# Six-piece image transform with softmax units at the ends of products, and two feed-forward operations on GpSimd

## The chip, the cores and the metric

The kernel runs on the 8 cores of one Trainium2 chip, one image of the batch on each core, with no traffic between cores. The time of a run is device microseconds (us) of the slowest core. PE is TensorE (matrix products and transposes), DVE is VectorE, ACT is ScalarE, POOL is GpSimd, SP is the queue that issues the DMAs.

## The reference, cut to what matters

```python
# layer 0: convolution that makes attention logits, for 3 heads of 32 channels
x = x + conv_attn(group_norm(x))       # x: 8 x 96 x 56 x 56
#   qk = [q*scale ; k]                 1x1 products of the normalised image, 64 channels per head
#   logits = conv7x7(qk, w_dm) + b     49 logits per pixel and head
#   attn = softmax(logits, over 49);   out = sum over the 7x7 window of v * attn;   then w_proj
# layer 1 on tokens t (3136 x 96 per image)
t = t + linear_attention(layer_norm(t))            # 6 heads, no softmax
t = t + ffn(layer_norm(t))
#   ffn: xq = fp8(z);  h = f16(W1q @ xq);  h = relu(f16(h + b1q))      384 hidden units = 3 x 128
#        y = f16(W2q @ fp8(h));  y = f16(y + b2q)                      W1q, W2q, b1q, b2q are fp8 values
```

## The kernel before, in words

Every engine runs its own instruction stream in order. `order()` writes one list of stage names, and `run` lets each engine go through this list and issue its part of each stage; an engine that has no function for a stage skips it. Waits between engines are semaphores inside the functions. So where a stage stands in `order()` decides what is queued behind it on each engine that has a part of it.

**The convolution.** For each of three heads `h`, the 7x7 convolution is done as seven products `k` (named ZERO, HALF, TWO, MTWO, ONE, MONE, INF) between transformed images and transformed weights. A product is 24 matmuls on PE in two groups of 12 (`conv(h, k, 0)` and `conv(h, k, 1)`; the last product has only the first group). What a product needs: `raw(h, n)` (PE products of the image, four pieces, copied by ACT into `dx`); `xf` (`transform`, on DVE: `scalar_tensor_tensor` operations from `dx` through `gx` and `rx` into the planes `pl`); `qk` (ACT rounds a plane to f16 `qkh`, then POOL subtracts to get the low part `qkl`). In the first head the weights are made too. `evac` empties a product's bank, by ACT or by DVE (MTWO with 7 operations, MONE with 6, INF with 1), into logits `lg`.

**The softmax units.** The logits of a head make four units `g`. `soft_max(g)`: PE transposes (4, line 725), DVE `mx` (maximum) and `ex` (subtraction), ACT `ex` (exponential). `soft_exp(g)`: DVE `sm` (sum), `rs` (reciprocal), two `exw` multiplications. `probs(g)`: PE transposes (8, line 738), ACT copies `ah`, DVE subtracts `al`. The transposes of `soft_max(g)` wait for `al` of unit g-2. The units of head h-1 run inside the products of head h; those of the last head run after the loop.

**The feed-forward stage.** The list `SLOT` is run once per step for seven chunks of 448 tokens, each stage delayed by a number of steps. For a new chunk, DVE takes statistics (`ln2`: four `tst`, four `tmv`), POOL makes the reciprocal root (`rstd`: add, power) and DVE normalises it in the next step (`ln2_n`: `zn`, `q`). For older chunks `hidden(t, m)`, m = 0, 1, 2: ACT copies a bank to `h16` (two buffers), relu with bias by ACT for m = 0 and 1 and by DVE for m = 2, DVE casts to fp8 `h8`. `ffn_out`: PE product, ACT copy `y16`, DVE adds the bias (`ffn_bias`), POOL adds the residual into `xo`, SP sends it out. `warm` are products of PE whose results nobody reads.

`quantise` rounds the feed-forward weights to fp8 and back (8 casts on DVE); `image_bias` is one pass of ACT over the image, 96x3136.

## Time and profile before

| | |
|---|---|
| median of 3 runs | 299.63 us (299.44 to 299.98) |
| the profiled execution's own time | 300.61 us |
| its span, first to last instruction, slowest core | 298.9 us (cores: 296.2 to 298.9) |
| PE busy | 261.9 us, 88% |
| DVE busy | 215.5 us, 72% |
| ACT busy | 134.5 us, 45% |
| POOL busy | 69.1 us, 23% |
| chain that ended last | PE 48%, DVE 31%, issue 7%, ACT 5%, POOL 5% |

Times inside the kernel are us from the start of the span. Up to 79.2 us the image is normalised and the first head runs; head 1 runs to 122.5 us, head 2 to 160.6 us; then the weighted sums, the projection and the linear attention up to 252 us, and the feed-forward stage to the end. A busy PE is not always a PE at its peak, and PE's products overlap each other, so spaces between starts say more than durations.

### The profile page before, as it was taken

Reading aid. Unit: us, or ns where it says so; the run is one execution under the profiler, and the core shown is the slowest. Engines: PE = TensorE matmul, PEld = TensorE weight load, DVE = VectorE, ACT = ScalarE, POOL = GpSimd, SP = SyncE. Lnnn points to the kernel's source line nnn. Section 1 sums busy time; section 2 is a strip of 40 time slices with the busy share of each in tenths; the row PEclk is TensorE's granted clock in tenths of the full one; section 3 lists DMA queues with packets and bytes.
Section 4 is the critical chain, followed back from the end, with each engine's and each line's share of the span. In section 5 each row is a group of like instructions: output and inputs, shape, how many; then the busy total and the mean of one; then the engine's idle time right before and its main releaser. Section 6 shows DMA issues by size and latency. Waiting matters only on the chain.

```text
span 298.9 us, 5550 instructions; the slowest of 8 cores (296.2 to 298.9 us)
## 1 busy us (share of the span) xinstructions
PE 261.9 (88%) x2115; PEld 172.2 (58%) x2115; DVE 215.5 (72%) x518; ACT 134.5 (45%) x256; POOL 69.1 (23%) x100
## 2 busy tenths in 40 slices
PE   1997969899998699996998888989999997999883
PEld 0434546655666355774676467668888654554541
DVE  2586699954988678878688966576778552579962
ACT  0048132654661425233234554447666520077882
POOL 8502000211211201221112020042222321134442
PEclk9997798999999799999799995779999999999998
DMA  6720000000000000000000000000000000000111
GB/s 164 192 54 2 0 1 0 2 0 2 1 0 0 2 0 2 2 0 0 2 0 0 2 2 1 3 0 2 4 0 2 3 2 0 0 3 23 48 39 54
DMA packets 3682, 4.62 MB, mean 15 GB/s; under 512 B 2246, under 2 KB 3303, under 8 KB 3607
## 3 DMA queue, kind: packets, MB, share of 16 engines
q1 hardware_dynamic: 3656, 4.27, 5.7%
q8 instruction: 17, 0.28, 0.4%
q14 instruction: 9, 0.07, 0.1%
HBM read 3.07 MB, written 1.20 MB: 14 GB/s over the span
## 4 chain that ended last, share of the span: by engine, by line
PE 48%; DVE 31%; issue 7%; ACT 5%; POOL 5%; DMA 2%; POOLq 0%; DVEq 0%; ACTq 0%
PE bank L685 11%; PE bank L597 7%; PE bank L757 6%; PE bank L786 6%; PE bank L775 5%; PE bank L664 3%; POOL trs L574 3%; DVE pl L1149 3%; DVE al L1286 2%; DVE exw L1277 2%; DMA x<-in_x 2%; DVE rx L1149 2%; DVE tst L1307 2%; PE bank L646 2%; DVE mx L1260 2%
## 5 line engine op out<-in xcount | busy, mean ns | idle before, releaser
L685 PE MATMUL bank<-qkh,wch 128*98 128x419 f16 x156 | 55.8, 358 | 0.1
L685 PE MATMUL bank<-qkl,wch 128*98 128x419 f16 x156 | 55.3, 354 | 0.0
L685 PE MATMUL bank<-qkh,wcl 128*98 128x419 f16 x156 | 55.1, 353 | 0.0
L568 POOL TENSOR_TENSOR qkl<-pl,qkh 128x465 f16<-128x465 f32 x18 | 19.5, 1084 | 107.9 <-ACT qkh L876 107.9
L1291 DVE TENSOR_TENSOR vl<-bank,vh 100x388 f16<-100x388 f32 x49 | 25.2, 558 | 11.6 <-ACT vh L876 11.4
L832 PE MATMUL bank<-w1t 96*128 96x384 bf16 x156 | 31.6, 326 | 0.0
L597 PE MATMUL bank<-x 96*128 96x512 bf16 x73 | 25.0, 498 | 6.5 <-DMA x<-in_x 6.5
L685 PEld LDWEIGHTS bank<-qkh,wch 128*98 128x98 f16 x156 | 20.2, 129 | 12.0 <-issue 3.1
L973 ACT ACTIVATE ex<-ex,sc 98x392 f32<-98x392 f32 x12 | 7.5, 623 | 40.3 <-DVE ex L1263 40.3
L685 PEld LDWEIGHTS bank<-qkh,wcl 128*98 128x98 f16 x156 | 20.2, 129 | 9.4
L685 PEld LDWEIGHTS bank<-qkl,wch 128*98 128x98 f16 x156 | 20.1, 129 | 7.7
L757 PE MATMUL bank<-ident,strip 97*100 97x97 f32 x196 | 23.2, 269 | 0.0
L876 ACT ACTIVATE vh<-bank 100x388 f16<-100x388 f32 x49 | 22.0, 501 | 1.9 <-PE bank L757 1.1
L832 PEld LDWEIGHTS bank<-w1t 96*128 96x128 bf16 x156 | 14.6, 98 | 9.1 <-issue 1.5
L757 PEld LDWEIGHTS bank<-ident,strip 97*100 97x100 f32 x196 | 19.1, 140 | 0.9 <-DVE vl L1291 0.3
L786 PE MATMUL bank<-z_sb,ph 97*96 97x448 f32 x42 | 18.9, 589 | 0.7 <-ACT zx L876 0.7
L876 ACT ACTIVATE qkh<-pl 128x465 f16<-128x465 f32 x21 | 12.3, 584 | 14.9 <-DVE pl L1149 14.9
L775 PE MATMUL bank<-ah,vh 100*128 100x48 f16 x196 | 18.6, 186 | 0.0
L775 PE MATMUL bank<-ah,vl 100*128 100x48 f16 x196 | 18.4, 185 | 0.0
L775 PE MATMUL bank<-al,vh 100*128 100x48 f16 x196 | 18.4, 185 | 0.0
L597 PEld LDWEIGHTS bank<-x 96*128 96x128 bf16 x73 | 8.2, 118 | 17.4 <-issue 7.3
L879 ACT ACTIVATE wch<-bank,wsc 128x392 f16<-128x392 f32 x13 | 7.1, 589 | 23.6 <-PE bank L646 22.6
(194 smaller groups left out, 539.6 us busy)
## 6 DMA issues: line engine op xcount, KB each, us to landing
out<-xo SPq DMA_DIRECT2D x7, 168.0 KB, 2.1
ah<-in_L_conv_w_dm SPq DMA_DIRECT2D x1, 600.2 KB
pl<-in_L_conv_w_dm SPq DMA_DIRECT2D x1, 600.2 KB, 13.0
x<-in_x SPq DMA_DIRECT2D x1, 504.0 KB, 5.6
x<-in_x SPq DMA_DIRECT2D x1, 336.0 KB, 6.2
x<-in_x SPq DMA_DIRECT2D x2, 168.0 KB, 7.1
ws<-in_L_ffn_W SPq DMA_DIRECT2D x2, 144.0 KB
ws<-in_L_conv_w_qkv SPq DMA_DIRECT2D x1, 108.0 KB
```

What stands on the lines that cost most here:

```text
L568: e.tensor_tensor(qkl[:, k, :], pl[:, k, :], qkh[:, k, :], ALU.subtract).then_inc(qk_lo, 1)
L574: e.tensor_tensor(trs[:, n % 2, :], trs[:, n % 2, :], mhalf[0:PT, :], ALU.pow).then_inc(trs_ok, 1)
L597: e.matmul(bank[:, 0:512], x1_high[:, 0:128], x1_high[:, 0:512], start=True, stop=True)
L664: last = e.matmul(raw_bank(g)[64 * f:64 * f + 64, 0:(r1 - r0) * WP], wqk[:, h, :], xp_v[:, 2 * r0 + f:2 * r1:2, :], start=True, stop=True)
L685: last = e.matmul(conv_bank(gg), wt[:, weight(k, part), y * 2 * NO:(y + 1) * 2 * NO], rhs, start=(part == 0 and y == 0 and term == 0), sto ...
L757: last = e.transpose(win_ps[q % 3][0:NQ, b * CA:(b + 1) * CA], strip_buf[t % STRIPS][:, o:o + NQ], ident[0:CA, 0:CA])
L775: last = e.matmul(z_ps[zg % 2][:, o:o + NH * T * T], v[:, q % VR, b, :], a[0:NQ, blk, :], start=(n == 0), stop=(n == 2))
L786: last = e.matmul(proj_ps[0:C, 0:CP], ph[:, h, :], zv[:, :, h * T * T:(h + 1) * T * T], start=(h == 0), stop=(h == NH - 1))
L832: e.matmul(warm_ps[:, 0:FF * 128], w1t[:, 0:128], w1t[:, :], start=True, stop=True)
L876: return e.activation(out, in_, ACT.Copy)
L1149: e.scalar_tensor_tensor(out, a, by, b, ALU.mult, ALU.add).then_inc(xf_ok, 1)
L1291: e.tensor_tensor(vl[:, q % VR, :, 0:CA], win_v(q), vh[:, q % VR, :, 0:CA], ALU.subtract)\
```

## The change

The transform of heads 1 and 2 is cut into six pieces (planes TWO and MTWO apart from their `rx`, ONE and MONE apart from theirs), which stand at other places of the list. `soft_max(g)` is issued at the end of product k for unit 4h-4+k, `soft_exp` of the same unit after the first group of the next product, `probs` after its second group. `raw` of head 2 starts one product earlier. `quantise` runs on POOL, after the last product of head 0. `image_bias` comes after `soft_max(0)`, as before on ACT. In the feed-forward stage POOL takes the cast of `hidden(t, 1)` and the bias of `ffn_out`; for the last chunk ACT makes no relu, DVE does all three.

```diff
-XF_FREE = (2, 4, 6, 7)
+XF_FREE = (2, 2, 4, 4, 6, 7)
...
-    early = {(0, 0): [("w", HALF), ("qk", 0, 1), ("comb", TWO), ("xf", 0, 1)], (0, 1): [("xf", 0, 2)], (0, 2): [("xf", 0, 3)], (0, 5): [("xf", 1, 0)],
-             (1, 0): [("xf", 1, 1)], (1, 5): [("xf", 2, 0)], (2, 0): [("xf", 2, 1)]}
-    late = {(0, 0): [("comb", MTWO)], (0, 1): [("comb", ONE), ("strip", 0)], (0, 2): [("comb", MONE), ("bias",), ("strip", 1)],
-            (0, 3): [("raw", 1, 1)], (0, 4): [("raw", 1, 3)], (1, 1): [("xf", 1, 2)], (1, 3): [("xf", 1, 3), ("raw", 2, 1)],
-            (1, 4): [("raw", 2, 3)], (2, 1): [("xf", 2, 2)], (2, 3): [("xf", 2, 3)],
-            (0, 5): [("strip", 2)], (0, 6): [("strip", 3)],
-            (2, 6): [("strip", 4)]}
-    mid = {(0, 3): [("raw", 1, 0)], (0, 4): [("raw", 1, 2)], (1, 3): [("raw", 2, 0)], (1, 4): [("raw", 2, 2)]}
+    early = {(0, 0): [("w", HALF), ("qk", 0, 1), ("comb", TWO), ("xf", 0, 1), ("xf", 0, 2)],
+             (0, 1): [("xf", 0, 3), ("xf", 0, 4)],
+             (0, 2): [("xf", 0, 5)], (0, 5): [("xf", 1, 0)], (0, 6): [("xf", 1, 1)],
+             (1, 5): [("xf", 2, 0)], (1, 6): [("xf", 2, 1)]}
+    late = {(0, 0): [("comb", MTWO)], (0, 1): [("comb", ONE), ("strip", 0)],
+            (0, 2): [("comb", MONE), ("bias",), ("strip", 1)],
+            (0, 3): [("raw", 1, 1)], (0, 4): [("raw", 1, 3)], (0, 5): [("strip", 2)], (0, 6): [("xf", 1, 2), ("strip", 3)],
+            (1, 0): [("xf", 1, 3)], (1, 2): [("raw", 2, 1)],
+            (1, 3): [("raw", 2, 3)], (1, 6): [("xf", 2, 2)], (2, 0): [("xf", 2, 3)], (2, 6): [("strip", 4)]}
+    mid = {(0, 3): [("raw", 1, 0)], (0, 4): [("raw", 1, 2)], (1, 2): [("raw", 2, 0)], (1, 3): [("raw", 2, 2)]}
...
             out.append(("conv", h, k, 0))
+            if h and k in (1, 2):
+                out.append(("xf", h, k + 3))
+            if h and 1 <= k < 5:
+                out.append(("soft_exp", 4 * h - 5 + k))
             if h or k:
                 out.append(("evac", h - (k == 0), (k - 1) % NP))
-            out += early.get((h, k), [])
-            if h and 1 <= k < 5:
-                out.append(("soft_max", 4 * h - 5 + k))
-            out += mid.get((h, k), [])
+            out += early.get((h, k), []) + mid.get((h, k), [])
...
             if h and 1 <= k < 5:
-                out.append(("soft_exp", 4 * h - 5 + k))
-            if h and 2 <= k < 6:
-                out.append(("probs", 4 * h - 6 + k))
+                out.append(("probs", 4 * h - 5 + k))
             out += late.get((h, k), [])
-            if h == 1 and k == 0:
-                out += [("image_bias",), ("quantise",)]
+            if h and k < 4:
+                out.append(("soft_max", 4 * h - 4 + k))
+            if (h, k) == (0, 6):
+                out.append(("quantise",))
+            elif (h, k) == (1, 0):
+                out.append(("image_bias",))
...
         @block.gpsimd
+            def hidden(t, m):
+
+                if m != 1 or t == NCH - 1:
+                    return
+                e.wait_ge(h16b_ok, (FF - 1) * t + 2)
+                if t >= 2:
+                    e.wait_ge(y_mm, t - 1)
+                e.tensor_copy(h8[:, t % 2, 1, :], h16[:, (FF * t + 1) % 2, :], saturate=False).then_inc(h8p_ok, 1)
+
             def ffn_out(t):
 
+                e.wait_ge(y16_ok, t + 1)
+                e.tensor_scalar(y16, y16, b2q[:, 0:1], None, ALU.add).then_inc(y16b_ok, 1)
                 e.wait_ge(y16b_ok, t + 1)
...
         @block.scalar
                 e.wait_ge(hid_mm, f + 1)
-                e.wait_ge(h8_ok, max(f - 1, 0))
+                if m == 1:
+                    e.wait_ge(h8_ok, 2 * t)
+                elif m == 2:
+                    e.wait_ge(h8_ok, 2 * t + 1)
+                elif t:
+                    e.wait_ge(h8p_ok, t)
                 h = h16[:, f % 2, :]
                 copy(h, hid_ps[m][:, 0:CP]).then_inc(h16_ok, 1)
-                if m < FF - 1:
+                if m < FF - 1 and t < NCH - 1:
                     e.wait_ge(h16_ok, f + 1)
                     e.activation(h, h, ACT.Relu, bias=b1q[:, m:m + 1]).then_inc(h16b_ok, 1)
...
         @block.vector
                     stepped(flat(rx, 0, 2), flat(gx, 1, 3), -0.5, flat(gx, 2, 4))
+                elif step == 2:
                     stepped(pl[:, TWO, :], rx[:, 0, :], 2.0, rx[:, 1, :])
                     stepped(pl[:, MTWO, :], rx[:, 0, :], -2.0, rx[:, 1, :])
...
             def hidden(t, m):
                 f = FF * t + m
                 h = h16[:, f % 2, :]
+                if m == 1 and t < NCH - 1:
+                    return
                 if m == 0 and t >= 2:
                     e.wait_ge(y_mm, t - 1)
-                if m == FF - 1:
+                if m == 0 and t < NCH - 1:
+                    e.wait_ge(h16b_ok, (FF - 1) * t + 1)
+                else:
                     e.wait_ge(h16_ok, f + 1)
-                if m < FF - 1:
-                    e.wait_ge(h16b_ok, (FF - 1) * t + m + 1)
-                else:
                     e.tensor_scalar(h, h, b1q[:, m:m + 1], 0.0, ALU.add, ALU.max).then_inc(h16c_ok, 1)
-                    e.wait_ge(h16c_ok, t + 1)
+                    e.wait_ge(h16c_ok, t + 1 + (m if t == NCH - 1 else 0))
                 e.tensor_copy(h8[:, t % 2, m, :], h, saturate=False).then_inc(h8_ok, 1)
 
-            def ffn_bias(t):
-                e.wait_ge(y16_ok, t + 1)
-                e.tensor_scalar(y16, y16, b2q[:, 0:1], None, ALU.add).then_inc(y16b_ok, 1)
```

## Rows read from the trace of the kernel before

**Rows 1.** Windows: busy us of each engine (instructions), granted clock, heads 1 and 2.

```profile
79.20:122.50 43.30, 38.77 (x225) 25.32 (x226) 35.27 (x65) 20.23 (x35) 7.89 (x8) 0.96 0.00 1
122.50:160.60 38.10, 34.12 (x210) 24.38 (x208) 31.25 (x57) 11.83 (x25) 7.70 (x8) 0.96 0.00 0
```

**Rows 2.** Timeline of PE: start, us, what, [idle before, its releaser].

```profile
94.00 0.34 PE L685 MATMUL bank<-qkh,wch 128*98 128x419 f16 x1
...
100.05 0.52 PE L725 MATMUL bank<-ident,lg 98*98 98x98 f32 x4 [3.75 <-DVE al L1286]
...
142.47 0.78 PE L725 MATMUL bank<-ident,lg 98*98 98x98 f32 x4 [3.30 <-DVE al L1286]
```

**Rows 3.** Timeline of DVE in head 1.

```profile
82.50 1.12 DVE L1149 SCALAR_TENSOR_TENSOR rx<-gx 128x930 f32<-128x930 f32 x1
83.65 1.32 DVE L1149 SCALAR_TENSOR_TENSOR pl<-rx 128x465 f32<-128x465 f32 x2
...
85.11 1.24 DVE L1202 CAST ws<-ws 96x384 fp8e5<-96x384 f32 x1
...
90.98 1.60 DVE L1149 SCALAR_TENSOR_TENSOR dx<-dx 128x1395 f32<-128x1395 f32 x1
...
97.70 1.25 DVE L1277 TENSOR_TENSOR exw<-ex,rs 98x196 f32<-98x196 f32 x2
...
108.52 0.56 DVE L1228 TENSOR_TENSOR ev<-ev,bank 98x392 f32<-98x392 f32 x1
...
111.84 0.56 DVE L1260 TENSOR_REDUCE mx<-bank 98x8 f32<-98x392 f32 x1
...
113.70 0.56 DVE L1269 TENSOR_REDUCE sm<-ex 98x8 f32<-98x392 f32 x1 [0.69 <-ACT ex L973]
...
114.53 0.64 DVE L1277 TENSOR_TENSOR exw<-ex,rs 98x196 f32<-98x196 f32 x2
115.31 1.04 DVE L1286 TENSOR_TENSOR al<-bank,ah 100x392 f16<-100x392 f32 x2
116.44 2.10 DVE L1149 SCALAR_TENSOR_TENSOR gx<-dx 128x1860 f32<-128x1860 f32 x1
```

**Rows 4.** Timeline of POOL in head 1.

```profile
85.00 1.13 POOL L568 TENSOR_TENSOR qkl<-pl,qkh 128x465 f16<-128x465 f32 x1 [3.51 <-ACT qkh L876]
...
97.40 1.07 POOL L568 TENSOR_TENSOR qkl<-pl,qkh 128x465 f16<-128x465 f32 x1 [6.83 <-ACT qkh L876]
```

**Rows 5.** Timeline of ACT in head 1.

```profile
84.83 2.90 ACT L941 ACTIVATE x<-x,bp 96x3136 f32<-96x3136 f32 x1
```

**Rows 6.** Groups of POOL by form: count | busy us, mean ns | idle before.

```profile
L556 POOL COPY strip<-xp 97x1960 f32<-97x1960 f32 x2 | 3.7, 1874 | 14.4 <-issue 14.4
...
L523 POOL CAST identb<-ident 128x128 bf16<-128x128 f32 x1 | 0.3, 290 | 0.1
```

**Rows 7.** Timeline of DVE in the feed-forward stage.

```profile
267.77 0.56 DVE L1367 TENSOR_TENSOR q<-zn,trs 112x384 fp8e5<-112x384 f32 x1
...
272.34 0.80 DVE L1367 TENSOR_TENSOR q<-zn,trs 112x384 fp8e5<-112x384 f32 x1
...
273.60 0.38 DVE L1383 CAST h<-h 128x448 fp8e5<-128x448 f16 x1
...
275.62 0.40 DVE L1383 CAST h<-h 128x448 fp8e5<-128x448 f16 x1
...
276.57 0.56 DVE L1363 TENSOR_TENSOR zn<-bank,tmv 112x384 f32<-112x384 f32 x1 [0.32 <-POOL trs L574]
```

**Rows 8.** Timeline of POOL in the feed-forward stage.

```profile
271.69 1.03 POOL L586 TENSOR_TENSOR xo<-x,strip 96x448 f32<-96x448 f32 x1
...
275.50 1.04 POOL L574 TENSOR_TENSOR trs<-trs,mhalf 112x4 f32<-112x4 f32 x1
```

**Rows 9.** Timeline of ACT in the feed-forward stage.

```profile
271.12 0.55 ACT L876 ACTIVATE h<-bank 128x448 f16<-128x448 f32 x1 [0.45 <-PE bank L857]
271.69 0.67 ACT L1024 ACTIVATE h<-h,b1q 128x448 f16<-128x448 f16 x1
```

More of the change, by code:

```diff
@@ L314, in build @@
         names = """
[L315 removed]
+         abs_ok sum_mm sc_ok wmax_ok wmax_mm z_ok2 h8p_ok wsc_ok w_flat_in back_ok x_in0 x_in1 x_in2 x_in3 w_dm_in w_qk_in w_in const_ok dm_pad_ok wqk_pe wqk_ok wt_pe wch_ok wcl_ok tap_ok tapd_ok ring_ok comb_ok
          quant_ok quant_ok2 prep_pe prep_ok bias_ok
@@ L539, in _, with quantise @@
             e.memset(s_ring.rearrange("p k (y c) -> p k y c", c=KH)[:, :, 0:WIN + 2:WIN + 1, :], 0.0).then_inc(ring_ok, 1)
+            def quantise():
+                e.wait_ge(w_in, 16 * NW)
+                e.tensor_copy(s_w1q, s_w1, saturate=False)
+                e.tensor_copy(s_w2q, s_w2, saturate=False)
+                e.tensor_copy(s_b1q, s_b1, saturate=False)
+                e.tensor_copy(s_b2q, s_b2, saturate=False).then_inc(quant_ok, 1)
+                e.wait_ge(quant_ok, 1)
+                e.tensor_copy(s_w1b, s_w1q)
+                e.tensor_copy(b1q[:, :], s_b1q)
+                e.tensor_copy(b2q[:, :], s_b2q)
+                e.tensor_copy(s_w2b, s_w2q).then_inc(quant_ok2, 1)
             def strip_part(t):
@@ L586, in ffn_out @@
                 e.tensor_tensor(xo[:, t % 2, :], x1[:, t * CP:(t + 1) * CP], y16, ALU.add).then_inc(o_ok, 1)
-            run({"qk": qk, "strip": strip_part, "tok_t": rstd, "tok_split": tok_split,
-                 "ln2": lambda t: rstd(NCH + t), "ffn_out": ffn_out})
+            run({"qk": qk, "quantise": quantise, "strip": strip_part, "tok_t": rstd, "tok_split": tok_split,
+                 "ln2": lambda t: rstd(NCH + t), "hidden": hidden, "ffn_out": ffn_out})
         @block.tensor
@@ L860, in ffn_out @@
             def ffn_out(t):
-                e.wait_ge(h8_ok, FF * (t + 1))
+                e.wait_ge(h8_ok, 2 * (t + 1) + (1 if t == NCH - 1 else 0))
+                e.wait_ge(h8p_ok, min(t + 1, NCH - 1))
                 e.wait_ge(y16_ok, t)
@@ L1172, in transform @@
                     stepped(flat(rx, 0, 2), flat(gx, 1, 3), -0.5, flat(gx, 2, 4))
+                elif step == 2:
                     stepped(pl[:, TWO, :], rx[:, 0, :], 2.0, rx[:, 1, :])
                     stepped(pl[:, MTWO, :], rx[:, 0, :], -2.0, rx[:, 1, :])
-                elif step == 2:
+                elif step == 3:
                     stepped(flat(dx, 1, 4), flat(dx, 1, 4), -4.0, flat(dx, 3, 6))
                     stepped(flat(rx, 0, 2), flat(dx, 1, 3), -0.5, flat(dx, 2, 4))
+                elif step == 4:
                     stepped(pl[:, ONE, :], rx[:, 0, :], 1.0, rx[:, 1, :])
@@ L1373, in hidden @@
                 h = h16[:, f % 2, :]
+                if m == 1 and t < NCH - 1:
+                    return
                 if m == 0 and t >= 2:
                     e.wait_ge(y_mm, t - 1)
-                if m == FF - 1:
+                if m == 0 and t < NCH - 1:
+                    e.wait_ge(h16b_ok, (FF - 1) * t + 1)
+                else:
                     e.wait_ge(h16_ok, f + 1)
-                if m < FF - 1:
-                    e.wait_ge(h16b_ok, (FF - 1) * t + m + 1)
-                else:
                     e.tensor_scalar(h, h, b1q[:, m:m + 1], 0.0, ALU.add, ALU.max).then_inc(h16c_ok, 1)
-                    e.wait_ge(h16c_ok, t + 1)
+                    e.wait_ge(h16c_ok, t + 1 + (m if t == NCH - 1 else 0))
                 e.tensor_copy(h8[:, t % 2, m, :], h, saturate=False).then_inc(h8_ok, 1)
-            def ffn_bias(t):
-                e.wait_ge(y16_ok, t + 1)
-                e.tensor_scalar(y16, y16, b2q[:, 0:1], None, ALU.add).then_inc(y16b_ok, 1)
-            run({"taps_dve": single, "largest": largest, "scales": scales, "xfp": first_part, "comb": combine, "w": weights_low, "low": low, "xf": transform, "bias": bias, "quantise": quantise, "qk": qk,
+            run({"taps_dve": single, "largest": largest, "scales": scales, "xfp": first_part, "comb": combine, "w": weights_low, "low": low, "xf": transform, "bias": bias, "qk": qk,
                  "evac": evac, "soft_max": soft_max, "soft_exp": soft_exp, "probs": probs, "windows": windows,
                  "residual": residual, "tok_t": tok_transpose, "tok_n": tok_n, "gram_sum": gram_sum, "chain": chain,
-                 "attn": attn, "ln2": ln2, "ln2_n": ln2_n, "hidden": hidden, "ffn_bias": ffn_bias})
+                 "attn": attn, "ln2": ln2, "ln2_n": ln2_n, "hidden": hidden})
 _INS = ["x", "L0_conv_w_qkv", "L0_conv_b_qkv", "L0_conv_w_dm", "L0_conv_b_dm", "L0_conv_bias_table",
```

14 lines of the change are left out of this document (1 added, 13 removed).

## The prediction

> **What bounds the kernel now.** I read the clock and spans of all cores first (no die stands out, so the 298.9 us of the slowest core may be explained), then the chain that ended last, which goes to and fro between PE and DVE, then busy time by stage, and last the timelines of each engine in the two stages that the diff touches.
>
> In the heads PE is busy nine tenths of the time and DVE eight [rows 1]; neither is full, and what sets the pace is the order in which they wait for each other. Twice PE stands long, 3.75 and 3.30 us, each time before the transposes of a softmax unit that wait for DVE's `al` of an earlier unit [rows 2]. The granted clock of the two heads is 0.96, so part of them ran at the lower level [rows 1]. That is the loss which a new order can take back. How much is there: a group of twelve products takes about 2.15 us (94.00 to the idle's beginning at 96.30, with the end modelled) [rows 2]; heads 1 and 2 have 26 groups, 56 us, and with transposes and `raw` PE needs some 68 to 69. The two heads take 81.4 [rows 1]. So 12.6 us is the most that the order can give.
>
> The feed-forward stage has another bound. Its steps follow each other by a ring through DVE and POOL: statistics of a chunk on DVE, reciprocal root on POOL, then `zn`, `q`, the residual, one cast `h8` and the next statistics on DVE. One power on POOL ended at 271.7, where the residual addition began, the next at 275.50 + 1.04 = 276.54 [rows 8]: 4.83 us a step. DVE has the casts, the relu and the bias of older chunks to do while POOL works, and still stands 0.32 us before `zn` until POOL is done [rows 7]. So in that place DVE's work is covered.
>
> **The change, part by part.**
>
> *The bias and the cast taken from DVE* (about 0.3 us each) stand in that covered place: gain 0. The cover is POOL's 1.3 us of reciprocal root.
>
> *The cast on POOL.* No row shows a cast of 128x448 there. Nearest: a cast of 128 elements a row took 0.29 and a copy of 1960 took 1.87 [rows 6], which makes 0.865 ns an element and 0.57 for 448. The upper bound is the two-input addition of 448, 1.03 [rows 8]. I take 0.57 as it is one-input work, and 0.6 for the bias. (The Trainium skill, GPSIMD Engine Reference, "Elementwise — side-by-side cycle accounting", gives 1.8 cycles an element as the best loop; by it, an estimate of 0.67, and each step below would be 0.1 longer. No run here shows which.)
>
> *The new ring.* POOL does the cast behind the reciprocal root of the newer chunk. ACT's copy for `hidden(t+1, 0)` needs that buffer back, so it waits for POOL's cast, where DVE's cast let it start before. What is late next: copy to relu 0.57, relu 0.67 [rows 9], then DVE's `h8`, behind which the next statistics are queued. From `h8` to the end of the power it was 276.54 - 273.60 = 2.94 [rows 7, 8]. Ring: 0.57 + 0.06 of semaphores + 0.57 + 0.67 + 0.03 + 2.94 = 4.84. That is the present 4.83. It is 0.3 longer than the first such step, 4.55 (no addition on POOL yet: `q` at 267.77 follows a power by 0.61, so that ended at 267.16, the next at 271.7), and 0.55 longer than the last, 4.3, which lacks the attention residual that lies between `q` and `h8` (273.1 to 273.6) [rows 7, 8]. So 0.3 + 0 + 0 + 0.55 = 0.85 for the four steps. Behind the last of them ACT reaches the chunk-6 products 1.3 late (its copy for chunk 5 waits for POOL too); relu by DVE in the last chunk gives 0.7 back, and the bias in line with the addition on POOL costs 0.2 to 0.3. Tail without anything more: +1.7.
>
> *Contention.* Work with two SBUF inputs on DVE stands while POOL streams: `q` beside the addition took 0.80 against 0.56 [rows 7, 8], and `exw` beside a `qkl` 1.25 against 0.64 [rows 3, 4]. A cast from f32 to fp8 stood too: 1.24 for 384 elements until the `qkl` of 85.00 to 86.13 was over [rows 3, 4]. The power on POOL stops no cast: 0.40 beside it, 0.38 alone [rows 7, 8]. Now POOL has, right behind the power, 0.57 + 0.6 + 1.03 = 2.2 us of streaming work, while DVE goes through `zn`, `q`, the residual and `h8`. `h8` wants to start about 1.9 after the power (0.63 + 1.24 of ACT), just when the addition begins; if the addition is first, `h8` waits until 2.7 to 2.9, 0.75 to 0.95 more in each of three steps, 2.4 in all. If `h8` is first, 0. I take about half, 1.2. Tail: **+2.9**, bounds +1.7 and +4.1. With POOL's two operations at 1.03 each the ring alone is 5.3, +0.5 in each of four steps, and the tail reaches +6. (The Trainium skill, SBUF — State Buffer, "Who interferes with whom", says that casts in a two-port mode block against GpSimd for a whole instruction, whoever issues first. The f32 cast agrees, 1.24; the 0.40 beside the power does not. Applied to every `h8` it gives +4.1 and speaks against this change.)
>
> *The order in the heads.* I replayed it from 77.3, up to which nothing moves. DVE empties MONE until 81.9 as now, then does `rx` and planes TWO, MTWO (1.15 + 1.24) [rows 3] before INF is emptied; PE's transposes for unit 0 wait for INF. POOL's eight casts of `quantise` (by the price above 0.43, 0.51 and two short ones, twice: 2.6) run beside these two-input operations. If they alternate, DVE loses up to 1.4; if not, 0. I take 1.4, since `exw` and `q` show that DVE waits for a started POOL operation. INF is then done at 86.0, and PE, through product (1,0) at 83.5, stands 2.4 us where it stood 0. `dx`, `rx` (1.6 + 1.13) bring DVE to 89.0; the present `quantise` on DVE, 2.25, is saved in that.
>
> Unit 0 then goes `mx`, `ex`, exponential: from 111.84 to 113.70 in a unit of now, 1.86 [rows 3]. On ACT, `image_bias` is queued behind the exponential and takes 2.90 [rows 5], from 90.9 to 93.8 (now it runs ahead of it, at 84.83, where ACT has nothing else to do). Behind it wait `evac` of product (1,0), a `qkh` and then `ah` of unit 0: 95.5. DVE's `al` is done at 96.1, unit 1 starts there, its `exw` at 99.8 after plane INF (1.2), and product 3 begins at 102.0, against 94.00 [rows 2], but with `raw` pieces 0 and 1, two `probs` and one more `soft_max` done, which now cost PE the stretch to 107.2. From here PE is full: group, `raw`, group, `probs`, `raw`, transposes come to 7.4 a product, unit 3's `mx` at 109.3. Then DVE is full: 2.7 of unit 3 and `exw` 0.6 beside a `qkl` 1.3, MTWO in seven operations 3.3 (108.52 to 111.84), `al` 1.0, the transform of head 2 from `gx` on 3.9: 121.5 [rows 3]. With `qkh` and `qkl` product (2,0) starts at 123.3, now 122.5. So +0.8 at the end of head 1.
>
> Head 2 begins like head 1 (INF behind `rx` and two planes, `qkl` twice beside MONE, 1.8 lost), but without `quantise` and `image_bias`. A unit is a ring: transposes 0.35, `mx` to `exw` 3.35, 0.6 when a `qkl` runs beside `exw`, PE's `probs` 0.7, `ah` and `al` 1.1: 5.5 to 6.1, against PE's own 4.3 + 0.7 + 0.35 + 0.1 = 5.45. Units 4 to 7 go so, `probs` of unit 7 ends at 153.9, and products 5 and 6, 6.45, end at 160.35, now 160.55: the 3.30 wait is gone, and several of 0.6 to 2 have come. DVE has no backlog there, so MONE and INF are empty 1.5 earlier, but PE's fixed products ahead of `soft_max(8)` let 0.6 of it through. Heads: **-0.6**. Bounds: `quantise` free and no `qkl` beside MONE or `exw`, -0.6 - 1.4 - 1.8 - 1.2 = -5.0; lower clock after two of the new waits that is not hidden behind DVE, and POOL's casts at twice the price, +2.5.
>
> No DMA is moved, and SP waits only for the finished `xo`. Six pieces instead of four add no operation (all steps have the same shapes); the earlier `XF_FREE` waits are long past; `raw` one product earlier meets a `dx` that was read at 89.0. I cost these at 0; the cover of the two last is a product and more of slack.
>
> **Sum.** -0.6 + 2.9 = +2.3. The profiled execution took 300.61, 1.7 more than its span, and stands 1.0 above the median; the same +2.3 on the median of 299.63 gives 301.9, and I say 301.8.
>
> **Rivals.** (a) Faster: in head 2 the unit ring stays below PE's 5.45, because POOL's `qkl` falls between the `exw` and not beside them. Then PE alone sets the pace from 123.3: 32.5 us to 155.8, 4.7 earlier than now; with +2.9 in the tail, 297.8. For it: 12.6 us are to be had, and my ring is within 0.65 of PE's. Against: in units 4 and 5 a piece of the transform, 1.2 to 1.3, stands between `ex` and `sm` and makes the ring longer. It decides once the heads give more than 2.9. Chance 0.28. (b) The heads' small gain and a tail with no stall cancel, or an error of mine of 1 to 2 us does it: within 0.2%, 299.0 to 300.2, chance 0.14. (c) My forecast, slower by 1 to 3.6 us (300.6 to 303.2), stalls of `h8` in some steps: 0.42. (d) POOL's operations cost 1 us each, the ring goes to 5.3 and more: tail +4.4 to +6, 303.4 to 305; the 0.29 of the short cast speaks against it. 0.16.
>
> **How the numbers follow.** 0.2% is 0.6 us, about what a measurement can tell from no change. Faster is (a), 0.28; same (b), 0.14; slower (c) and (d), 0.58. The range leaves out the lower third of (a) and the upper half of (d): 297.2 to 304.4. Its centre is no mean; (c) alone spans 300.6 to 303.2.
>
> **What would show it.** Tail: the space between two powers on POOL (4.83 now) at 4.8 to 5.7, ACT's first copy of a chunk released by POOL, `h8` at 0.38 or far longer. Heads: PE's idle at the transposes of unit 0, released by DVE, some 1.2 to 2.4; `ah` of unit 0 behind `image_bias`; start of product (2,0) near 123.3; PE's last product near 160.3. I would be wrong if DVE overtakes in head 1, so that (2,0) starts before 121, or if POOL's cast takes well under 0.4.

## The result and the profile after

The changed kernel takes 308.61 us (median of 4 runs, 307.96 to 308.94) where the kernel before, run beside it, takes 299.81 (median of 4, 299.44 to 301.14): a ratio of 1.0283 [1.0247, 1.0319], 2.8% slower. The direction was forecast; the size was not: +2.2 us were forecast, with 304.4 as the upper end, and +8.8 came.

Two stretches hold it. The first goes from the last weight preparation of head 0 (`wpt,wv` at 72.16 before) to the last product of head 2. I call it the heads' stretch; its two ends are read in every trace below.

PE before (start, duration, what):

```profile
72.16 0.41 PE L712 MATMUL bank<-wpt,wv 32*97 32x96 f32 x2
...
160.18 0.34 PE L685 MATMUL bank<-qkl,wch 128*98 128x419 f16 x1
```

PE after, the same two ends and the units in between (in brackets the idle time before, and its releaser):

```profile
71.98 0.41 PE L741 MATMUL bank<-wpt,wv 32*97 32x96 f32 x2
...
85.02 0.52 PE L754 MATMUL bank<-ident,lg 98*98 98x98 f32 x4 [1.48 <-DVE lg L1278]
...
91.92 0.88 PE L767 MATMUL bank<-ident,exw 98*100 98x98 f32 x8 [2.10 <-DVE exw L1301]
...
122.69 0.38 PE L714 MATMUL bank<-qkh,wch 128*98 128x419 f16 x1 [2.54 <-POOL qkl L586]
...
135.97 1.54 PE L767 MATMUL bank<-ident,exw 98*100 98x98 f32 x8 [2.74 <-DVE exw L1301]
...
144.41 0.84 PE L767 MATMUL bank<-ident,exw 98*100 98x98 f32 x8
...
156.73 0.89 PE L767 MATMUL bank<-ident,exw 98*100 98x98 f32 x8 [0.56 <-DVE exw L1301]
...
163.52 0.34 PE L714 MATMUL bank<-qkl,wch 128*98 128x419 f16 x1
```

88.02 us before, 91.54 after: +3.5, where -0.2 was forecast for this point (and -0.6 with what comes behind it). The 91.54 is that of core 0, the slowest; five of the eight cores take 91.4 to 91.6 and three 90.1 to 90.3, where the kernel before has 87.9 to 88.8. The two long waits for `al` [rows 2] are gone; in their place PE waits four times, 1.48 to 2.74 us, for `lg`, `exw` and `qkl`. The windows that answer to [rows 1] say where it falls: head 1 takes 43.67 instead of 43.30, head 2 41.34 instead of 38.10, and there the granted clock has gone from 0.96 to 0.92 while it is 1.00 in head 1.

```profile
79.02:122.69 43.67, 37.50 (x225) 24.16 (x226) 34.86 (x59) 20.76 (x35) 14.48 (x16) 1.00 0.00 1
122.69:164.03 41.34, 36.05 (x209) 25.43 (x210) 33.10 (x58) 12.47 (x25) 8.09 (x8) 0.92 0.00 0
```

The second stretch is the feed-forward stage. Timeline of POOL, DVE and ACT after, one step of it, and the last bias:

```profile
284.33 1.16 POOL L592 TENSOR_TENSOR trs<-trs,mhalf 112x4 f32<-112x4 f32 x1
285.45 0.55 POOL L606 CAST h<-h 128x448 fp8e5<-128x448 f16 x1
...
286.00 1.41 POOL L611 TENSOR_SCALAR strip<-strip,b2q 96x448 f16<-96x448 f16 x1
286.10 0.54 ACT L906 ACTIVATE h<-bank 128x448 f16<-128x448 f32 x1 [1.38 <-POOL h L606]
286.12 0.92 DVE L1391 TENSOR_TENSOR q<-zn,trs 112x384 fp8e5<-112x384 f32 x1
286.67 0.67 ACT L1059 ACTIVATE h<-h,b1q 128x448 f16<-128x448 f16 x1
...
287.44 0.39 DVE L1408 CAST h<-h 128x448 fp8e5<-128x448 f16 x1 [0.41 <-PE bank L894]
287.49 1.23 POOL L615 TENSOR_TENSOR xo<-x,strip 96x448 f32<-96x448 f32 x1
...
288.54 0.38 DVE L1335 BATCH_NORM_AGGREGATE tmv<-tst 112x2 f32<-112x6 f32 x4
...
289.00 0.35 POOL L590 TENSOR_SCALAR trs<-tmv 112x4 f32<-112x4 f32 x1 [0.28 <-DVE tmv L1335]
...
289.44 1.16 POOL L592 TENSOR_TENSOR trs<-trs,mhalf 112x4 f32<-112x4 f32 x1
...
296.37 1.16 DVE L1408 CAST h<-h 128x448 fp8e5<-128x448 f16 x1
...
302.32 1.40 POOL L611 TENSOR_SCALAR strip<-strip,b2q 96x448 f16<-96x448 f16 x1 [0.73 <-ACT strip L906]
```

From power to power it is 289.44 - 284.33 = 5.11 us, where [rows 8] had 4.83; the four steps take 5.08, 5.11, 5.11 and 5.11 (4.56, 4.83, 4.81 and 4.30 before): +1.9. From the end of the last power to the end of the span it is 16.6 (290.60 to 307.2), before 13.25 (285.65 to 298.9): +3.35. The last product of head 2 comes 3.3 later; with 1.9 and 3.35, and 0.3 less between the stretches, that is the 8.3 by which the two spans differ (307.2 and 298.9).

### The profile page after: what moved, and what is told of

Read it like the earlier page. It is cut to its first block, busy times and chain, and to the rows that moved or that the text cites. A ratio compares the mean times of both kernels' runs of the same rounds, so it can differ in the third digit from the quotient of the medians.

```text
span 307.2 us, 5557 instructions; the slowest of 8 cores (303.3 to 307.2 us)
## 1 busy us (share of the span) xinstructions
PE 264.1 (86%) x2115; PEld 172.4 (56%) x2115; DVE 215.1 (70%) x499; ACT 133.6 (43%) x254; POOL 90.7 (30%) x121
## 4 chain that ended last, share of the span: by engine, by line
PE 49%; DVE 28%; issue 7%; POOL 7%; ACT 6%; DMA 2%; POOLq 0%; DVEq 0%; ACTq 0%
PE bank L714 11%; PE bank L626 7%; PE bank L786 6%; PE bank L815 6%; PE bank L804 4%; PE bank L693 3%; DVE pl L1184 3%; PE bank L767 2%; POOL trs L592 2%; DVE exw L1301 2%; POOL strip L611 2%; DMA x<-in_x 2%; DVE dx L1184 2%; PE bank L675 2%; DVE al L1310 2%
## 5 line engine op out<-in xcount | busy, mean ns | idle before, releaser
L861 PE MATMUL bank<-w1t 96*128 96x384 bf16 x156 | 32.8, 335 | 0.0
L1310 DVE TENSOR_TENSOR al<-bank,ah 100x392 f16<-100x392 f32 x24 | 12.6, 560 | 12.5 <-ACT ah L906 12.3
L906 ACT ACTIVATE qkh<-pl 128x465 f16<-128x465 f32 x21 | 12.2, 585 | 16.6 <-DVE pl L1184 16.6
L767 PE MATMUL bank<-ident,exw 98*100 98x98 f32 x96 | 11.4, 266 | 9.3 <-DVE exw L1301 8.2
L906 ACT ACTIVATE ah<-bank 100x392 f16<-100x392 f32 x24 | 10.8, 493 | 18.7 <-PE bank L767 18.7
L590 POOL TENSOR_SCALAR trs<-tmv 112x4 f32<-112x4 f32 x14 | 3.5, 249 | 50.2 <-DVE tmv L1335 50.2
```

The source lines that it names most:

```text
L767: last = e.transpose(probs_bank(g, vy)[0:NQ, px:T * (HB - 1) + px + 1:T], exw[:, g % 2 * 2 + vy, o:o + NQ], ident[0:HB, 0:HB])
L861: e.matmul(warm_ps[:, 0:FF * 128], w1t[:, 0:128], w1t[:, :], start=True, stop=True)
L906: return e.activation(out, in_, ACT.Copy)
L1310: e.tensor_tensor(probs_v(al, g, vy), probs_ps(g, vy), probs_v(ah, g, vy), ALU.subtract)\
```

## The experiments

The times are against the kernel before, run on the same chip; a ratio is turned into us with the median of that kernel's runs beside it, 299.8 to 300.5.

**1. The heads' part alone.** It has the new order, the six pieces and `quantise` on POOL; the feed-forward stage is that of before. Of its edit, against the changed kernel, this is POOL's line.

```diff
-            run({"qk": qk, "quantise": quantise, "strip": strip_part, "tok_t": rstd, ..., "hidden": hidden, "ffn_out": ffn_out})
+            run({"qk": qk, "quantise": quantise, "strip": strip_part, "tok_t": rstd, ..., "ffn_out": ffn_out})
```

> Only the part of the change that touches the heads (six pieces, softmax units at the ends of products, quantise on POOL); the feed-forward stage as before. Theory A (the loss is the sum of two places, heads and tail, each readable in the changed kernel's trace): TensorE's last product ends 3.3 us later than before, the time rises by about 3.0 us, 1.0%. Theory B (my forecast of the heads stands, -0.6 us, and the late arrival in the full kernel is that of another core): -0.6 us, within 0.2% or just under.

Measured: 1.0097 [1.0062, 1.0133], +2.9 us. Seven cores pass the heads' stretch in 91.4 to 91.6 us. Core 4 takes 89.74: its granted clock in head 2 is 1.00, that of the others 0.92.

**2. The feed-forward part alone**, the heads as before (the same line).

```diff
-            run({"qk": qk, "quantise": quantise, "strip": strip_part, ...
+            run({"qk": qk, "strip": strip_part, ..., "hidden": hidden, "ffn_out": ffn_out})
```

> Only the feed-forward part of the change (cast of hidden(t,1) and bias on POOL, last chunk's relu on DVE); heads as before. Theory A: four steps of 5.1 us and an end section 3.3 us longer, +5.3 us, 1.8%. Theory B (my forecast of the tail): +2.9 us, bounds +1.7 and +4.1.

Measured: 1.0208 [1.0193, 1.0224], +6.2 us. The steps are 5.39, 5.12, 5.11 and 5.11. The two parts add up to 3.05%, the whole has 2.83%: they can be studied apart.

**3. Of the feed-forward part, the cast on POOL and the last chunk's relus on DVE.** The bias stays on DVE (against the changed kernel).

```diff
             def ffn_out(t):
-                e.wait_ge(y16_ok, t + 1)
-                e.tensor_scalar(y16, y16, b2q[:, 0:1], None, ALU.add).then_inc(y16b_ok, 1)
```

> Only the cast of hidden(t,1) on POOL and the last chunk's relu on DVE; the bias stays on DVE, heads as before. Theory A (POOL's bias of 1.4 us is what is dear, the cast's ring of 4.84 alone nearly covers): +0.85 in four steps, +1.3 by ACT's late copy, -0.7 by the last chunk: about +1.4 us, 0.5%; steps of 4.85 us. Theory B (waiting for POOL's cast is the loss, whatever POOL does next): +4 us or more, steps of 5.1.

Measured: 1.0131 [1.0115, 1.0147], +3.9 us. The cast costs 0.55, as forecast, but the steps are 5.34 to 5.41. POOL and DVE in one of them:

```profile
272.40 0.55 POOL L588 CAST h<-h 128x448 fp8e5<-128x448 f16 x1
...
272.93 1.03 POOL L595 TENSOR_TENSOR xo<-x,strip 96x448 f32<-96x448 f32 x1
...
273.06 1.31 DVE L1382 TENSOR_TENSOR q<-zn,trs 112x384 fp8e5<-112x384 f32 x1
```

The cast pushes the addition back to where `q` wants to start. Before, `q` ran beside the end of the addition and took 0.80 [rows 7]; now it stands through all of it. I had looked for this stall at `h8`, behind a bias; without the bias it hits `q`.

**4. Of the feed-forward part, the bias on POOL.** The cast stays on DVE (against the kernel before).

```diff
             def ffn_out(t):
+                e.wait_ge(y16_ok, t + 1)
+                e.tensor_scalar(y16, y16, b2q[:, 0:1], None, ALU.add).then_inc(y16b_ok, 1)
```

> Only the bias of ffn_out on POOL; the cast stays on DVE, heads as before. Theory A (the 1.4 us bias is the loss: it holds q until it is over, 0.4 in each of three steps, the addition behind it reaches h8, and at the end two biases stand in line, 1.05 more each): +3 to +4.5 us, steps of 5.2 to 5.6. Theory B (the bias hides behind the ring, only the cast's ring costs): +1 us at most.

Measured: 1.0159 [1.0144, 1.0173], +4.8 us; two of the four steps are 5.37 and 5.34, and 16.5 stand behind the last power. POOL and DVE:

```profile
271.66 1.42 POOL L584 TENSOR_SCALAR strip<-strip,b2q 96x448 f16<-96x448 f16 x1
...
273.16 1.05 POOL L588 TENSOR_TENSOR xo<-x,strip 96x448 f32<-96x448 f32 x1
273.30 1.16 DVE L1385 CAST h<-h 128x448 fp8e5<-128x448 f16 x1
```

Here is the stall of `h8` that I had forecast, 0.77 in a step. And the bias takes 1.42 us, more than the bound of 1.03 that I had set. The parts cost 3.9 and 4.8 alone but 6.2 together: with cast and bias both ahead of it the addition comes later than `q` and `h8` (287.49 in the profile after) and stops neither.

**5. The heads' part, with products that nobody reads in PE's two long waits.**

```diff
+            if (h, k) == (2, 0):
+                out.append(("spin_gap", 8, 8))
             out.append(("conv", h, k, 0))
...
+                if (h, k) == (2, 1):
+                    out.append(("spin_gap", 9, 9))
                 out.append(("probs", 4 * h - 5 + k))
...
+            def spin_gap(count, done):
+                e.wait_ge(prep_ok, done)
+                spin(count, prep_ps)
```

> The heads' part of the change alone, and two bursts of 8 matrix products whose result nobody reads: one in PE's wait of 2.5 us ahead of product (2,0), one in its wait of 2.7 us ahead of the probs of unit 4. Nothing else is altered; nothing of the computation is left out. Theory clock (head 2 is slow because PE runs at the lower level after these waits; the core that stayed at 1.00 in head 2 had a span 2.4 to 3.1 us shorter): the granted clock of head 2 rises from 0.92 to 0.96 or more, and the time goes from +2.9 us to between 0 and +1.0 against the kernel before. Theory collisions (the waits themselves and exw beside qkl are the loss): within 0.6 us of +2.9 again.

(The second burst has 9 products, not 8.) Measured: 1.0017 [0.9993, 1.0041], +0.5 us. In the profiled execution all eight cores take 89.7 us for the stretch, with the granted clock at 1.00 through heads 1 and 2 (below I call this the clock kept); that is what core 4 of experiment 1 showed of itself. The two ends on the slowest core:

```profile
71.59 0.41 PE L739 MATMUL bank<-wpt,wv 32*97 32x96 f32 x2
...
161.27 0.34 PE L712 MATMUL bank<-qkl,wch 128*98 128x419 f16 x1
```

So behind the wait of 2.74 us, in which PE did nothing, the lower of the two levels (1.2 instead of 2.4 GHz) was granted for a while (the window from 137.31 to 144.41 of the profile after has 0.65), and that is worth 1.8 us of the stretch. It read like the answer, and was half of one: the order before has long waits too.

**6. The heads' part, with the qk stage of heads 1 and 2 behind `probs`.**

```diff
-            if ahead < NP * NH:
+            if ahead < NP * NH and not h:
                 out.append(("qk", *divmod(ahead, NP)))
             if h and 1 <= k < 5:
                 out.append(("probs", 4 * h - 5 + k))
+            if ahead < NP * NH and h:
+                out.append(("qk", *divmod(ahead, NP)))
```

> The heads' part of the change alone, with the qk stage of heads 1 and 2 put behind the probs of its product instead of ahead of them, so that POOL's qkl is issued later and no longer beside DVE's exw. Theory collisions: exw of head 2 falls from 1.25 to 1.51 us to about 0.64, each unit's ring is 0.6 to 0.8 us shorter, and the time goes from +2.9 to between 0 and +1.0 us against the kernel before. Theory clock: PE still waits for exw more than 2 us at unit 4, the granted clock of head 2 stays near 0.92, and the time stays at +2 to +3.5.

Measured: 0.9923 [0.9902, 0.9944], -2.3 us; the stretch is 87.2 on all cores. More than the theory gave: `exw`, 1.25 to 1.51 in head 2 when a `qkl` runs beside it, is back at 0.64 in all four units, and the rings of these units take 5.81, 6.63 and 5.44 from `exw` to `exw`. DVE, and then PE:

```profile
133.65 0.64 DVE L1286 TENSOR_TENSOR exw<-ex,rs 98x196 f32<-98x196 f32 x2
...
139.46 0.64 DVE L1286 TENSOR_TENSOR exw<-ex,rs 98x196 f32<-98x196 f32 x2
```

```profile
134.34 0.88 PE L758 MATMUL bank<-ident,exw 98*100 98x98 f32 x8 [2.04 <-DVE exw L1286]
```

Behind that wait of 2.04 the clock still falls: it is 0.66 from 135 to 140, so the 87.2 is not at the clock kept.

**7. The kernel before, with the last chunk's relus on DVE.**

```diff
-                if m < FF - 1:
+                if m < FF - 1 and t < NCH - 1:
                     e.wait_ge(h16_ok, f + 1)
                     e.activation(h, h, ACT.Relu, bias=b1q[:, m:m + 1]).then_inc(h16b_ok, 1)
```

> The kernel before, with one piece of the change: in the last chunk alone the three hidden products get their bias and relu on DVE in one operation instead of on ACT in a second one. Theory: the end, which goes copy, relu, cast three times behind the last power, gets 0.4 to 0.9 us shorter, about 0.7, so a ratio near 0.998. Rival: DVE's operation stands between the casts and gives the gain back, 0 us.

Measured: 0.9985 [0.9966, 1.0004], -0.45 us, not told from zero by the time. From the last power to POOL's last addition the trace has 10.1 us instead of 10.7.

**8. The cast on POOL ahead of the reciprocal root.**

```diff
+            def ln2(t):
+                if t >= 2:
+                    cast(t - 2)
+                rstd(NCH + t)
...
-                 "ln2": lambda t: rstd(NCH + t), "hidden": hidden, ...
+                 "ln2": ln2, "hidden": hidden, ...
```

> The kernel before with the cast of m = 1 on POOL as in the change (and the last chunk's relu on DVE), but queued on POOL ahead of the reciprocal root of the newer chunk instead of behind it; the bias stays on DVE. Theory order (the cast costs because it starts the residual addition just when DVE's q wants to run, and gives ACT its buffer back late): q is back at 0.8 us or less, the steps between powers come from 5.38 back to 4.7 to 4.9 us, and the time is -0.5 to +0.8 us against the kernel before. Rival (any streaming cast on POOL costs that much, wherever it stands): +3 to +4.4 us, as with the cast behind the power.

(The last chunk's relus are on DVE here too, as in 3.) Measured: 1.0008 [0.9993, 1.0023], +0.25 us, as theory order had it. `q` is at 0.80 as forecast; but three steps are 4.8, 5.2 and 5.2, between the two theories. What is left is DVE's `h8`, which now starts while POOL's cast runs:

```profile
273.37 0.56 POOL L597 CAST h<-h 128x448 fp8e5<-128x448 f16 x1 [0.76 <-ACT h L1048]
...
273.48 0.69 DVE L1408 CAST h<-h 128x448 fp8e5<-128x448 f16 x1
```

So the place in POOL's queue was worth most of the 3.9 us, and the best place that I tried still gains nothing.

**9. The kernel before, with the late qk and nothing else.** The same edit as in 6.

> The kernel before, with nothing of the change, and the qk stage of heads 1 and 2 put behind the probs of its product. It asks whether what the late qk gave to the new order of the heads (from +2.9 to -2.3 us) is a repair of a loss that the change brought in, or a gain that any order would have. In the kernel before all four exw of head 2 and two of head 1 also take 1.25 us, beside a qkl. Theory common: they go to 0.64, and the time is 1.5 to 3.5 us below the kernel before. Theory order: PE's two long waits here are for DVE's al, and the qk put later only delays the next product; the time is within 1 us of the kernel before, or above it.

Measured: 1.0016 [0.9997, 1.0034], +0.5 us. By the time alone that is theory order. The trace says otherwise. Five cores pass the stretch in 84.9 us, three in 88.0 to 88.9. Here are, for core 2 and then core 5, the 22.04 us that follow the same wait of 3.13 us for `al` (columns as in the windows above):

```profile
98.86:120.90 22.04, 20.56 (x108) 12.02 (x109) 15.84 (x28) 7.76 (x15) 2.65 (x2) 0.86 0.01 1
```

```profile
96.82:118.86 22.04, 20.42 (x123) 12.62 (x124) 18.51 (x33) 9.49 (x19) 3.97 (x4) 1.00 0.01 2
```

At a granted clock of 0.86 PE got through 108 instructions, at 1.00 through 123. The spans are 299.1 and 290.1 us. The time of a run is that of its slowest core; in each of the 12 runs that core had a mean granted clock of 0.943 or less, and it was not always the same one. PE's waits are a little shorter than before (3.13 us for 3.75), five cores kept the clock through them and gained 3 us, and the kernel's time shows none of it.

**10. The feed-forward part, with half of the bias on each engine.**

```diff
-                e.tensor_scalar(y16, y16, b2q[:, 0:1], None, ALU.add).then_inc(y16b_ok, 1)
-                e.wait_ge(y16b_ok, t + 1)
+                e.tensor_scalar(y16[:, 0:CP // 2], y16[:, 0:CP // 2], b2q[:, 0:1], None, ALU.add).then_inc(y16b_ok, 1)
+                e.wait_ge(y16b_ok, 2 * (t + 1))
```

> The feed-forward part of the change alone, with the bias divided: POOL does 224 of its 448 columns and DVE the other 224, in the place where DVE did all of them before. Theory POOL full (a step of 5.11 us is POOL's five operations, 0.32 + 1.16 + 0.55 + 1.41 + 1.25, and hand-over): POOL's bias takes about 0.75, the steps fall from 5.11 to between 4.6 and 4.9, the end behind the last power from 16.6 to about 14.6 to 15, and the time goes from +6.2 to between +2 and +3.5 us. Theory ring (the addition meets q or h8 wherever POOL starts it): the steps stay at 5.1 or rise towards 5.4, as with the cast alone, only the end gets shorter, and the time is +4.5 us or more.

Measured: 1.0218 [1.0194, 1.0242], +6.5 us. The steps are 5.35, not 4.6 to 4.9; POOL now stands 1.42 us in each. POOL and DVE:

```profile
277.12 0.85 POOL L593 TENSOR_SCALAR strip<-strip,b2q 96x224 f16<-96x224 f16 x1
...
278.05 1.03 POOL L597 TENSOR_TENSOR xo<-x,strip 96x448 f32<-96x448 f32 x1
...
278.57 0.77 DVE L1401 CAST h<-h 128x448 fp8e5<-128x448 f16 x1
```

That POOL is full was my reading of the 0.28 us that it had left in a step. It falls: with less to do on POOL the addition comes earlier, meets `h8`, and the step gets longer.

**11. The feed-forward part, with the bias as a two-input operation on a broadcast column.**

```diff
-                e.tensor_scalar(y16, y16, b2q[:, 0:1], None, ALU.add).then_inc(y16b_ok, 1)
+                e.tensor_tensor(y16, y16, b2q[:, 0:1].to_broadcast([C, CP]), ALU.add).then_inc(y16b_ok, 1)
```

> The feed-forward part of the change alone, with POOL's bias written as a two-input operation on a broadcast column instead of an operation with a scalar for each partition. Theory form (1.41 us for 96x448 is the price of that form): it takes about 1.03, as the two-input addition of 448 does, the steps fall from 5.11 to about 4.8, and the time from +6.2 to between +3.5 and +4.5 us. Theory type (f16 in and out, or writing over its input, is slow on POOL in any form): it takes 1.3 us or more, steps 5.0 to 5.2, and the time stays at +5.5 to +6.5.

Measured: 1.0173 [1.0147, 1.0200], +5.2 us. The form was the price: 0.93 instead of 1.41. But the steps went up to 5.60, against both theories, and only the end got shorter. POOL and DVE:

```profile
277.53 0.93 POOL L593 TENSOR_TENSOR strip<-strip,b2q 96x448 f16<-96x448 f16 x1
...
277.67 1.20 DVE L1384 TENSOR_TENSOR q<-zn,trs 112x384 fp8e5<-112x384 f32 x1
```

A `q` that starts 0.14 us behind the two-input bias takes 1.20; one that starts 0.12 behind the bias with a scalar took 0.92 in the profile after, and was done at 287.04 while that bias ran until 287.41. Behind the longer `q`, `h8` takes 0.69 instead of 0.38, beside the addition.

**12. The heads' part with the late qk and the unread products, and the last chunk of 7.** The edits of 5, 6 and 7 together.

> The heads' part of the change with the qk stage behind the probs and the two bursts of 8 unread matrix products, and of the feed-forward part only the last chunk's relus on DVE. If the three gains add up (late qk -2.3 against the kernel before, the last chunk -0.5, and the clock kept through two waits of 1.8 and 2.0 us some -0.5 to -1.5 more): 3.3 to 4.3 us below the kernel before, a ratio of 0.986 to 0.989. If the clock is worth nothing once the waits are short: -2.8 us, a ratio near 0.991.

Measured: 0.9882 [0.9844, 0.9920], -3.5 us; the stretch is 86.2 on all cores, at the clock kept. That is inside the first forecast (3.3 to 4.3), but the interval reaches the second as well.

**13. The kernel before, with unread products in its own two waits.**

```diff
+            if h and k == 2:
+                out.append(("spin_gap", (13, 11)[h - 1], 5 * h))
             if h and 1 <= k < 5:
                 out.append(("soft_max", 4 * h - 5 + k))
```

> The kernel before, with nothing of the change, and two bursts of matrix products that nobody reads in its own two long waits (13 products ahead of the transposes of unit 1, 11 ahead of those of unit 5). The stretch from the last weight preparation at 71 us to the last product of head 2 is 88.0 us before, 91.5 with the heads of the change, 89.7 with those and their bursts. Theory clock alone (the new order costs as much as the old one if both keep the clock): the old order has nothing to win, its stretch stays at 87.5 to 88 and the time within 0.6 us of the kernel before. Theory both (the old order loses as much by its lower clock as the new one, and the new order is itself longer): the stretch falls to 85.5 to 86.5, the time to 1.5 to 2.5 us below the kernel before, and the new order costs 3 to 4 us at either clock.

Measured: 0.9897 [0.9869, 0.9925], -3.1 us, more than either theory gave. PE, the two ends of the stretch and the first wait:

```profile
69.67 0.41 PE L719 MATMUL bank<-wpt,wv 32*97 32x96 f32 x2
...
88.30 3.10 PE L599 MATMUL bank<-x 96*128 96x512 bf16 x13
91.23 0.50 PE L732 MATMUL bank<-ident,lg 98*98 98x98 f32 x4
...
97.55 0.51 PE L732 MATMUL bank<-ident,lg 98*98 98x98 f32 x4 [0.81 <-DVE al L1293]
...
152.71 0.85 PE L745 MATMUL bank<-ident,exw 98*100 98x98 f32 x8 [1.22 <-DVE al L1293]
...
155.19 0.34 PE L692 MATMUL bank<-qkl,wch 128*98 128x419 f16 x1
```

85.5 us on all eight cores of the profiled execution, at the clock kept, where the kernel before has 87.9 to 88.8. So the old order loses 2.5 us by its clock and the new one 1.8: the clock does not make the new order the slower one, it hides 0.7 of the difference. At the clock kept it is 85.5 against 89.7: the new order itself is 4.2 us longer.

**14. The heads' part, with `probs` one product later, as before.**

```diff
-            if h and 1 <= k < 5:
-                out.append(("probs", 4 * h - 5 + k))
+            if h and 2 <= k < 6:
+                out.append(("probs", 4 * h - 6 + k))
```

> The heads' part of the change alone, with probs put back to one product later, as before (the image pieces, the softmax units at the ends of products, and quantise stay as changed). Theory probs (the new order is longer because PE has to wait, 2.1 us for unit 0 and 2.7 for unit 4, until a unit that began at the end of the product before is through DVE): both waits go, the clock of head 2 is back at 0.96 or more, the stretch falls from 91.5 to 88.5 us or less, and the time from +2.9 to between -0.5 and +0.5 against the kernel before. Theory DVE (the unit is as late whatever PE does meanwhile; al comes as much later as probs): the waits come back ahead of the transposes, the stretch stays at 89.5 to 92, the time at +1.5 to +3.5.

Measured: 1.0014 [0.9994, 1.0034], +0.4 us. Seven cores take 86.9 us. They too lose the clock for a while, behind PE's wait of 1.95 us ahead of product (2,0) (0.72 from 119 to 125 on core 0). The eighth is at 0.87 in head 2 and takes 89.9, and that one sets the time. The waits that theory DVE expected do come back, but they cost less than those they replace. The two ends on core 0, and then PE of the slowest core:

```profile
69.72 0.40 PE L730 MATMUL bank<-wpt,wv 32*97 32x96 f32 x2
...
156.64 0.34 PE L703 MATMUL bank<-qkl,wch 128*98 128x419 f16 x1
```

```profile
139.57 0.86 PE L743 MATMUL bank<-ident,lg 98*98 98x98 f32 x4 [2.69 <-DVE al L1293]
...
149.47 0.52 PE L743 MATMUL bank<-ident,lg 98*98 98x98 f32 x4 [1.42 <-DVE al L1293]
```

So at least 89.7 - 86.9 = 2.8 of the 4.2 us go with the earlier `probs`; with the clock kept it might be more. What the other 1.4 or less are (pieces of the image elsewhere, `quantise` on POOL, `soft_max` at the ends of products) I did not try one by one; they stay open.

**15. The kernel before, with late qk, unread products (11 and 9) and the last chunk of 7.**

> The kernel before with the late qk, two bursts of unread products (11 and 9) in its two long waits, and the last chunk's relus on DVE: the same three additions as in the best version of the new heads (296.1 us, 0.988), on the old order. With the late qk alone, five cores of the old order kept the clock and came through the heads in 84.9 us, three did not and took 88.0 to 88.9, and the slowest core decides. Theory clock: all cores come to 84.5 to 85.5, the time is 4 to 6 us below the kernel before (0.980 to 0.987), below the best version of the new heads, whose stretch is 86.2. Rival (the bursts themselves delay the transposes, or the cores differ for another reason): 0 to -3 us, above the best version of the new heads.

Measured: 0.9859 [0.9831, 0.9888], -4.2 us, 296.37 against 300.50. All eight cores take 84.9 us for the stretch, at the clock kept. It beats both kernels, on the old order. Its interval overlaps that of experiment 12; the stretches, 84.9 and 86.2, differ on every core.

At the clock kept the late qk takes 3.5 us from the new order (89.7 to 86.2) and 0.6 from the old one (85.5 to 84.9), and leaves the two 1.3 apart instead of 4.2. So it removes 2.9 of the difference, about what the later `probs` removed in experiment 14. Probably the two repair the same loss, an `exw` beside a `qkl` that PE's early `probs` has to wait for; no run has both repairs on the new order, so this is argued and not shown.

## Why the prediction was wrong, by its own steps

**The heads, -0.6: the step that failed is the ring of the units in head 2, and with it the clock, which the sum had at nothing.** Forecast for the stretch were 87.8 us (88.0 - 0.2); it takes 89.7 with the clock kept and 91.5 after, so 1.9 come by the units and 1.8 by the clock. Up to head 2 the replay held. Measured from `wpt,wv`, the transposes of unit 0 were forecast at 13.8 and came at 13.0 (POOL's casts and DVE alternated, and it was POOL that waited: I took 1.4 us for it, and about 0.3 came, while the casts took 7.0 us, 81.26 to 88.24, for my 2.6); product (2,0) was forecast at 51.1 and came at 50.7. `ah` of unit 0 does stand behind `image_bias`, with no harm: that ends at 92.19 and `probs` of the unit at 92.80. From there it went wrong. From product (2,0) to the end of unit 7's `probs` 30.6 us were forecast; it takes 33.1 with the clock kept (experiment 5) and 34.9 after. DVE after, one turn in head 2:

```profile
146.44 0.56 DVE L1284 TENSOR_REDUCE mx<-bank 98x8 f32<-98x392 f32 x1
...
149.12 1.51 DVE L1301 TENSOR_TENSOR exw<-ex,rs 98x196 f32<-98x196 f32 x2
151.79 1.04 DVE L1310 TENSOR_TENSOR al<-bank,ah 100x392 f16<-100x392 f32 x2 [1.17 <-ACT ah L906]
152.75 0.56 DVE L1284 TENSOR_REDUCE mx<-bank 98x8 f32<-98x392 f32 x1
```

`mx` to `mx` is 6.31. The next unit's `mx` is queued behind this unit's `al`, and `al` behind `probs` on PE and `ah` on ACT, so the way through three engines is in the ring of every unit; and `exw` meets its `qkl` every time. I had written 5.5 to 6.1 for this ring, with 0.6 for a `qkl` beside `exw`; here `exw` takes 1.51 where it takes 0.64 alone, 0.87 more. Three turns, `probs` of unit 4 to `probs` of unit 7, take 18.9 us at the clock kept, 6.3 each, and 20.8 after. Without a `qkl` beside `exw`, and with the clock kept (experiment 12), they are 5.78, 5.44 and 5.45. The longest wait of PE in there is 2.74, where I had waits of 0.6 to 2. With `probs` in the next product, as before, the next unit's `mx` does not wait for it in every turn. At the clock kept unit 7's `probs` starts 82.9 us behind `wpt,wv` in the new order and 83.0 in the old one (152.71 - 69.67). It stands one product earlier in the list and comes no earlier in time, so two products, 6.8 us, follow it where one, 2.5, did. That is the 4.2.

**The lower clock** I had as a bound, "not hidden behind DVE", and as something that a new order could take back from the old one. It took little back: there is again a long wait, 2.74 us, and the clock is low behind it, as it was behind those of 3.75 and 3.30 [rows 2] (0.72 from 100 to 106 and 0.70 from 142.4 to 148 in the trace before). Both orders pay, 1.8 and 2.5 us.

**The feed-forward stage, +2.9.** The four steps were forecast to lose 0.85 by the ring and 1.2 by contention; they lost 1.9, so the sum is right by luck: its terms are not. The ring through POOL's cast is there as I drew it, in the step shown: ACT's copy is released by POOL's cast (286.10), the relu follows, then `h8`, and the power ends 3.16 behind the start of `h8`, where [rows 7, 8] gave 2.94. With 0.05 more at the hand-overs that makes 5.11 for my 4.84. In the two middle steps, which have the residual, DVE comes through `zn`, `q` (0.92, before 0.80) and the residual without a stop and is at `h8` at the same time within 0.1 us, so there the two ways are equally long. The stall of `h8` that I had half counted does not come in these steps. Why the root takes 0.2 us longer in the changed kernel is not settled.

The other step that failed is the bias: 0.6 taken, 1.03 the bound, 1.41 measured. In the steps it hides. At the end it does not: the last two chunks' biases stand in line with the addition, 1.40 each where DVE took 0.33 (both kernels' traces), 2.1 us for my "0.2 to 0.3"; and one `h8` (296.37) waits 0.77 for an addition. With the 1.3 and the -0.7 that I had, that is 3.5; measured 3.35. (The Trainium skill, GPSIMD Engine Reference, "Elementwise — side-by-side cycle accounting", gives about 1.8 cycles an element for its best loop and about 2.6 for `tensor_tensor`. The estimate of 0.67 from its best loop for the cast stands against a measured 0.55; by 2.6 cycles the estimate for 448 would be 0.97, near the 0.93 of the two-input bias and far from the 1.41 of the form that the change uses.)

**The rivals.** (d) had the right size for the feed-forward stage, +4.4 to +6, by a ring of 5.3; the ring is 5.11 and the rest is at the end. (a) needed the `qkl` between the `exw` and not beside them; in the change every `exw` of head 2 meets one. Where the late qk takes it away, and the clock is kept, two of the three turns are at PE's 5.45 (experiment 12). The first is 5.78: there stands the piece of the transform that I had held against (a).

## What to carry to other kernels

A step that is issued earlier in the list comes earlier only if what it waits for does; here the units' chain through DVE, PE and ACT set the time of `probs`, and the earlier place only moved work behind it. Work for an engine that looks free has to be placed by what it will meet: the addition met `q`, `h8` or nothing depending on what ran ahead of it on POOL, and less work on POOL made the step longer twice. And on eight cores, read each core's clock before believing a time: a gain of 3 us was hidden because in every run the slowest core was one with a low mean clock, in the trace a core that had lost it behind a wait, and bursts of useless products in the waits brought the gain out (experiment 15).
